# Routing rows in three parts, a shared expert that waits for its first weights only, and a bank of its own for the last output

## The diff under test

The routing weights and the routing rows of each expert are written as a rounded part (float32r) and the rest: `soft` is copied three times side by side, transposed in two groups of 32 rows times three, and the third block gets what rounding left; the rows of `route_w` arrive three times over (96 rows in place of 64), are rounded by ScalarE, and GpSimd writes the rest into the first block. A matmul over 96 rows of float32r then stands for the float32 matmul over 64. For the second pass the first four experts' rows are split during the last attention turn. The routing rows are loaded two experts ahead of their weights, on semaphores of their own. The shared expert's gate and up wait for their own weights only; its down weights are loaded after the first expert's. Its third block is halved around the one-hot matmul. The first scaling of expert weights moves behind the router. The warm-up between the routing transposes and the first front is left out, and the one behind the second pass's first front is halved (8 to 4). The last output of each pass goes to the bank of `x` (`BX`) and doesn't wait for the accumulation before.

```diff
@@ -281,9 +304,16 @@
         def route_of(q, f):
             return rw_again[f] if q == 1 and f < EARLY else rw[f]
+        def parts_of(q, f):
+            return rws_again[f] if q == 1 else rws[f]
         def loaded(q, f):
-            return 48 * (q + 1) if f < EARLY else 48
+            return 32 * (q + 1) if f < EARLY else 32
+        def routed(q, f):
+            return 16 * (q + 1) if f < EARLY else 16
         def scaled_by(q, f):
...
             def weights(q, f):
                 sp.dma_start(ew[f], expert_w[f]).then_inc(EW_IN[f], 16)
+            def routes(q, f):
+                sp.dma_start(route_of(q, f), route_w[f]).then_inc(RW_IN[f], 16)
             def scales(q, f):
-                sp.dma_start(route_of(q, f), route_w[f]).then_inc(EW_IN[f], 16)
...
@@ -381,9 +418,15 @@
             def head_decays(q):
                 sp.dma_start(hw[:, :, C_F2:], head_w[q][:, :, C_F2:C_CONV]).then_inc(S["head_g_in"], 16)
+            for f in range(2):
+                routes(0, f)
             for f in range(F):
+                if f + 2 < F:
+                    routes(0, f + 2)
                 scales(0, f)
                 weights(0, f)
+                if f == 0:
+                    sp.dma_start(shd[:, :, :], shared_down).then_inc(S["shared_down_in"], 16)
             sp.dma_start(carry[:, :], carry_in).then_inc(S["carry_in"], 16)
             sp.dma_start(wf1s, wf1).then_inc(S["small_in"], 16)
...
@@ -341,6 +372,11 @@
         def tail_bank(g):
             return pb[PR if g == 1 else TL]
+        def out_bank(q, i):
+            return pb[BX if i == PASS_STEPS[q] - 1 else BO]
         def item_bank(turn, name):
...
@@ -536,6 +580,15 @@
             constants()
+            def routes(q):
+                low = slice(0, GR)
+                for n, f in enumerate(f for i in range(PASS_STEPS[q]) for f, _, _ in experts_of(q, i)):
+                    pool.wait_ge(S["rw_hi"], F * q + n + 1)
+                    nc.gpsimd.tensor_tensor(parts_of(q, f)[low], route_of(q, f)[low], parts_of(q, f)[low].bitcast(f32),
+                                            ALU.subtract).then_inc(S["rw_lo"], 1)
+            routes(0)
             pool.wait_ge(S["ffn_over"], 1)
...
@@ -571,6 +625,12 @@
                     nc.scalar.copy(xnT[:, :, n * P:(n + 1) * P],
                                    pb[n][:, 0:W].rearrange("p (k t) -> p k t", k=KT)).then_inc(S["ln_ev"], 1)
+            def split_routes(q, i):
+                for f, _, _ in experts_of(q, i):
+                    act.wait_ge(RW_IN[f], routed(q, f))
+                    nc.scalar.copy(parts_of(q, f), route_of(q, f)).then_inc(S["rw_hi"], 1)
             def ffn(q):
...
@@ -578,6 +638,9 @@
                 cols = slice(c0 * P, c1 * P)
                 act.wait_ge(S["rt_shift"], q + 1)
                 nc.scalar.activation(lgt[:, c0:c1, 0:NE], lgt[:, c0:c1, 0:NE], ACT.Exp).then_inc(S["rt_exp"], 1)
+                if q == 0:
+                    for i in range(2):
+                        split_routes(q, i)
...
@@ -591,8 +654,10 @@
                     nc.scalar.activation(shs[m][0:mw, cols], pb[2 * m][0:mw, cols], ACT.Silu).then_inc(S["sh_silu"], 1)
                     if m == 0:
-                        act.wait_ge(S["rt_soft_tr"], q + 1)
-                        nc.scalar.copy(softT[:, cols], pb[7][0:NE, 0:(c1 - c0) * P]).then_inc(S["rt_softT"], 1)
+                        for a in range(NE // GR):
+                            act.wait_ge(S["rt_soft_tr"], 2 * q + a + 1)
+                            nc.scalar.copy(softT[a][:, cols], pb[6 + a][0:3 * GR, 0:(c1 - c0) * P]
+                                           ).then_inc(S["rt_soft_hi"], 1)
                 def spread(i):
...
                     spread(i)
                 for i in range(steps):
                     g = at + i
+                    if i + 2 < steps:
+                        split_routes(q, i + 2)
                     act.wait_ge(S["gu_full"], 3 * g + 1)
...
@@ -823,6 +890,11 @@
                         evacuate(q, name)
                     if prep and l in (1, 2):
                         softplus(q, l)
+                    if q == NQ - 1 and l == 4:
+                        act.wait_ge(S["pj_full"], ITEM_AT[NQ - 2, "v1"] + 1)
+                        for i in range(2):
+                            split_routes(1, i)
                     if l == 3:
                         act.preload_act_table_set("silu_and_others")
...
@@ -951,15 +1023,12 @@
                 def scale_weights(f):
                     dve.wait_ge(EW_IN[f], loaded(q, f))
                     w, scale = ew[f], scale_of(q, f)
                     V.tensor_tensor(w[:, C_QB:C_D1], w[:, C_QB:C_D1], scale[:, 0:384], ALU.mult)
                     V.tensor_tensor(w[64:P, C_D2:C_DQ], w[64:P, C_D2:C_DQ],
                                     scale[64:P, 384:640], ALU.mult).then_inc(S["scaled"], 1)
-                if q == 0:
-                    scale_weights(0)
                 dve.wait_ge(S["rt_flat"], q + 1)
...
@@ -976,7 +1045,17 @@
                 dve.wait_ge(S["rt_mexp"], q + 1)
                 link(V.reduce_sum(mk_, so, AX.X))
                 link(V.reciprocal(mk_, mk_))
-                V.tensor_tensor(so, so, mkb, ALU.mult).then_inc(S["rt_soft"], 1)
+                link(V.tensor_tensor(so, so, mkb, ALU.mult))
+                a0, a1 = c0 * NE // GR, c1 * NE // GR
+                V.tensor_copy(soft3[:, a0:a1], so.rearrange("p (a f) k -> p a (f k)", a=a1 - a0).unsqueeze(2)
+                              .broadcast_to([P, a1 - a0, 3, GR])).then_inc(S["rt_soft"], 1)
+                if q == 0:
+                    scale_weights(0)
+                low = slice(2 * GR, 3 * GR)
+                for a in range(NE // GR):
+                    dve.wait_ge(S["rt_soft_hi"], 2 * q + a + 1)
+                    V.tensor_tensor(softT[a][low, cols], pb[6 + a][low, 0:(c1 - c0) * P],
+                                    softT[a][low, cols].bitcast(f32), ALU.subtract).then_inc(S["rt_softT"], 1)
                 for m in range(SHT):
...
                         last = MM(pb[6][:, n * NE:(n + 1) * NE], xnT[:, kt, n * P:(n + 1) * P], gwT[:, kt, :],
                                   start=kt == 0, stop=kt == KT - 1)
                 last.then_inc(S["rt_logits"], 1)
-                def shared(m):
+                def shared(m, us=range(2)):
                     mw = min(P, ISH - m * P)
-                    for u in range(2):
+                    for u in us:
...
                     shared(m)
                 pe.wait_ge(S["rt_wd"], q + 1)
                 turned(wd, S["rt_wdt_tr"])
-                shared(SHT - 1)
+                shared(SHT - 1, [0])
                 pe.wait_ge(S["rt_wdt"], q + 1)
                 if q == 0:
...
@@ -1367,28 +1446,31 @@
                     last = MM(pb[7][:, W + (n - c0) * NE:W + (n - c0 + 1) * NE], wdT[:, n * P:(n + 1) * P], onehot[:, :],
                               start=True, stop=True)
                 last.then_inc(S["rt_flat"], 1)
+                shared(SHT - 1, [1])
                 warm(WARM_ROUTER, 6)
                 pe.wait_ge(S["rt_soft"], q + 1)
-                turned(soft.rearrange("p (n f) k -> p n (f k)", n=CHUNKS), S["rt_soft_tr"])
-                warm(WARM_SHORT, 6)
+                for a in range(NE // GR):
+                    for n in chunks:
+                        last = nc.tensor.transpose(pb[6 + a][0:3 * GR, (n - c0) * P:(n - c0 + 1) * P],
+                                                   soft3[:, n * (NE // GR) + a, :, :].rearrange("p r k -> p (r k)"), ident[:, :])
+                    last.then_inc(S["rt_soft_tr"], 1)
                 def front(i):
                     g = at + i
-                    for f, tok, col in experts_of(q, i):
-                        pe.wait_ge(EW_IN[f], loaded(q, f))
+                    pe.wait_ge(S["rw_lo"], F * q + (i + 1) * (1 + q))
                     if i >= 1:
                         pe.wait_ge(S["xe_made"], g)
                     for kt in range(KT):
                         for f, tok, col in experts_of(q, i):
                             last = MM(pb[BX][:, kt * W + col.start:kt * W + col.stop],
-                                      route_of(q, f)[:, kt * P:(kt + 1) * P], softT[:, tok], start=True, stop=True)
+                                      parts_of(q, f)[:, kt * P:(kt + 1) * P], softT[f * K8 // GR][:, tok], start=True, stop=True)
                     last.then_inc(S["x_full"], 1)
                     if i >= 1:
                         pe.wait_ge(S["we_ev"], g)
                     for f, tok, col in experts_of(q, i):
-                        last = MM(pb[BW][:, col], route_of(q, f)[:, 256:384], softT[:, tok], start=True, stop=True)
+                        last = MM(pb[BW][:, col], parts_of(q, f)[:, 256:384], softT[f * K8 // GR][:, tok], start=True, stop=True)
                     last.then_inc(S["we_full"], 1)
...
                     if i >= 1:
                         pe.wait_ge(S["aw_made"], g)
```

(67 more changed lines are left out.)

## What the kernel has to compute

```python
x = x + 0.5 * ffn(layernorm(x))       # expert layer, 8 fused experts of 8 small ones each, plus a shared expert
x = x + attention(layernorm(x))       # 16 heads, gated delta rule, 256 tokens
x = x + 0.5 * ffn(layernorm(x))       # the same expert layer again

# inside ffn, x (T, 256); flat, soft: (T, 8, 8)
scores = softmax(x @ gate_weight.T)                    # (T, 64)
topk_w, topk_idx = top_k(scores, 6)
w_dense = scatter(topk_w, topk_idx)                    # (T, 64)
flat = w_dense[:, inv_mapping]
scalar = flat.sum(-1)
soft = softmax(where(flat == 0, -1e9, flat), axis=-1)
def expert(muW, ..., w):                               # w = soft[:, f], 8 routing weights per token
    xe = x + w @ muW.T
    gate = silu(fused_linear(xe, gW, gqa, gqb, gs, w))
    up = fused_linear(xe, uW, uqa, uqb, us, w)
    return fused_linear(gate * up, dW, dqa, dqb, ds, w)
y = einsum('fth,tf->th', outs, scalar)
sh = silu(h @ sh_gate_W.T) * (h @ sh_up_W.T) @ sh_down_W.T
return y + sh
```

## The kernel as it stood

| | before |
|---|---|
| median of 3 runs | 431.59 us |
| the profiled execution's own time | 427.57 us |
| its span, slowest core (all cores 417.2 to 425.8) | 425.8 us |
| TensorE busy | 375.3 us (88%) |
| VectorE busy | 248.2 us (58%) |
| ScalarE busy | 180.4 us (42%) |
| GpSimd busy | 140.0 us (33%) |
| share of TensorE in the chain that ended last | 66% |
| TensorE busy from 26.2 to 98.4 us | 72.14 of 72.20 us |
| mean granted clock of TensorE, core 0 | 0.956 |

### Its profile

One profiled execution on the slowest core, in us unless ns is written; L12 is line 12 of the kernel. 1 busy time (PEld: TensorE's weight loads), 2 busy tenths in 40 slices (PEclk: granted clock), 3 DMA queues, 4 the chain that ended last, 5 costly groups with the idle time before them and its releaser, 6 DMA issues.

```text
span 425.8 us, 6483 instructions; the slowest of 8 cores (417.2 to 425.8 us)
## 1 busy us (share of the span) xinstructions
PE 375.3 (88%) x2210; PEld 318.4 (75%) x2210; DVE 248.2 (58%) x690; ACT 180.4 (42%) x373; POOL 140.0 (33%) x270
## 2 busy tenths in 40 slices
PE   6999999998786398799988999889988999899995
PEld 5777777776664287678887798877978878889973
DVE  4363444432556579948799487993876543434422
ACT  2031111101246974785648847388534554121110
POOL 8200000000002096655947349573397520000000
PEclk9699999999969699989999999998999999999998
DMA  7999970000006010401104020000194050000000
GB/s 162 296 315 313 336 214 8 2 0 0 2 1 152 20 25 2 136 14 52 25 2 150 1 79 22 2 0 2 29 294 197 21 143 0 2 2 0 2 0 12
DMA packets 13295, 32.28 MB, mean 76 GB/s; under 512 B 3408, under 2 KB 6864, under 8 KB 11728
## 3 DMA queue, kind: packets, MB, share of 16 engines
q1 hardware_dynamic: 13264, 31.88, 24.9%
HBM read 31.75 MB, written 0.13 MB: 75 GB/s over the span
## 4 chain that ended last, share of the span: by engine, by line
PE 66%; DVE 18%; ACT 7%; issue 4%; DMA 2%; POOL 2%; SPq 0%; ACTq 0%; POOLq 0%; DVEq 0%
PE pb L1419 7%; PE pb L1501 7%; DVE arena L1216 7%; PE pb L1529 5%; PE pb L1612 5%; PE pb L1421 4%; PE pb L1441 3%; PE pb L1385 3%; DVE arena L1166 3%; PE pb L1442 3%; PE pb L1406 3%; PE pb L1346 2%; PE pb L1315 2%; PE pb L1430 2%; DMA shd<-shared_down 2%
## 5 line engine op out<-in xcount | busy, mean ns | idle before, releaser
L527 POOL TENSOR_TENSOR arena<-arena 128x256 f32<-128x256 f32 x56 | 39.4, 724 | 68.0 <-ACT arena L734 39.1
L1216 DVE SCALAR_TENSOR_TENSOR arena<-pb,arena 128x255 f32<-128x255 f32 (+2 forms) x144 | 50.9, 426 | 9.2 <-ACT arena L674 9.2
L1501 PE MATMUL pb<-arena 128*128 128x192 f32 x224 | 50.4, 353 | 1.3 <-POOL arena L506 1.1
L1612 PE MATMUL pb<-xnT,arena 128*128 128x256 f32 (+1 forms) x192 | 39.9, 353 | 8.5 <-DVE arena L1216 8.0
L477 POOL TENSOR_TENSOR arena<-masks,arena 128x256 f32<-128x256 f32 x8 | 4.7, 614 | 121.1 <-DVE arena L1077 121.1
L503 POOL TENSOR_TENSOR arena<-arena 128x256 f32<-128x256 f32 x56 | 39.0, 696 | 14.3 <-PE pb L1501 14.3
L1501 PEld LDWEIGHTS pb<-arena 128*128 128x128 f32 x224 | 39.2, 206 | 3.2 <-POOL arena L506 2.8
L1612 PEld LDWEIGHTS pb<-xnT,arena 128*128 128x128 f32 x192 | 31.5, 192 | 13.3 <-DVE arena L1216 9.3
L1419 PE MATMUL pb<-arena 128*128 128x256 f32 (+1 forms) x192 | 39.5, 328 | 0.0
L1529 PE MATMUL pb<-arena 128*128 128x128 f32 x192 | 35.1, 303 | 4.4 <-ACT arena L628 4.1
L1529 PEld LDWEIGHTS pb<-arena 128*128 128x128 f32 x192 | 29.7, 205 | 9.7 <-ACT arena L628 9.1
(11 more groups left out here) (204 smaller groups left out, 740.1 us busy)
## 6 DMA issues: line engine op xcount, KB each, us to landing
arena<-expert_w SPq DMA_DIRECT2D x12, 1088.0 KB, 15.7
arena<-head_w SPq DMA_DIRECT2D x4, 1536.0 KB, 8.8
arena<-expert_scale SPq DMA_DIRECT2D x12, 320.0 KB, 13.3
arena<-gate_w SPq DMA_DIRECT2D x4, 514.0 KB, 3.9
arena<-out_w SPq DMA_DIRECT2D x4, 512.5 KB, 5.3
arena<-route_w SPq DMA_DIRECT2D x12, 96.0 KB, 12.2
arena<-head_w SPq DMA_DIRECT2D x4, 256.0 KB, 3.3
shw<-shared_gu SPq DMA_DIRECT2D x1, 704.0 KB, 5.7
```

The source lines that it names most:

```text
L527: nc.gpsimd.tensor_tensor(r2, r2, by.unsqueeze(3).broadcast_to([P, QH, nb, m]), ALU.mult).then_inc(S["kr_scaled"], 1)
L1216: V.scalar_tensor_tensor(out=whole, in0=shifted_in, scalar=small[:, hp, h, 4 * z + i:4 * z + i + 1], in1=whole, op0=ALU.mult, op1=ALU.add) ...
L1501: last = MM(bank[:, hh].rearrange("p z (n m) -> p z n m", m=m), krp[l % 2][:, h, :], later, start=True, stop=True)
L1612: last = MM(bank[:, (h - 2 * hh) * width:(h - 2 * hh + 1) * width], hw[:, h, c:c + P], xnT[:, kt, T - width:T], start=kt == 0, stop=kt == ...
```

## A guess before measuring

TensorE's own stream was taken to set the time where the change acts. First-pass fronts 5.4, start 2.8, last outputs 2.3 and second pass 1.3, less 0.5 for extra work, gave 11.3 us less: 420.3 us, predicted as 420, range 415.5 to 424.5.

## Timing with the edit

Run time went down by 4.7%.

The kernel after the change takes 409.92 us, the median of 4 runs, against 430.93 us of the kernel before (of 4 runs; the 431.59 us above were the median of 3); the ratio of their times is 0.9528, with a 95% interval of 0.946 to 0.9596: 4.7% faster, some 20 us. (A run of either kernel in which one die ran at a lower clock is left out of the ratio.) The forecast was 420 us with 415.5 to 424.5.

The account below looks back on a forecast made before the run.

Parts of the forecast that it names:

- One pass for the routing matmuls, first pass: First pass's turns: a front's 1.5 us falls to 0.5 to 0.7 us, 0.9 us less a turn, 5.4 us in six.
- The cost of changing the row count: First pass's fronts: about 1.5 us read as two records per float32 matmul; no term for the row count.
- 128 columns: Second pass's fronts: with moving operands of 128 columns the one-pass form is credited with 0.3 us only.
- The halved warm-up: Second pass: half of the 2.05 us of warm-up matmuls goes, 1 us.
- The start: Before the first gate matmul: 1.59 us wait and 0.9 us block go, copies cost about 1; with shorter fronts 2.8 us earlier.
- The last outputs: Last output of each pass: waits of 1.06 and 1.19 us for the accumulator bank go, 2.3 us in all.
- the forecast's fear: Both routers, every turn: new chains idle TensorE, 1.2 GHz for some microseconds, ending near 428 us; no chance of its own.
- The attention: Last attention turn: four to eight extra ScalarE copies, and GpSimd subtractions, cost about 0.5 us.

## Afterwards

### Why the prediction was right in its direction and wrong in its size

The forecast said 420 us, as 11.3 us less; measured were 409.92 us against 430.93, some 20 us less (ratio 0.9528, interval 0.946 to 0.9596). The main cause of the gain is the routing matmuls in three parts, 96 rows of float32r in place of 64 rows of float32. Put into the kernel alone, they brought it to 418.97 us (ratio 0.9688), by the ratio 13.4 us of the 20, and 10.0 of 16.5 us in the stages outside the attention. With float32 in place of float32r in the changed kernel, all else kept, it took 418.54 us. What remains is the order of work at the start (the scaling of expert weights), the last outputs and shorter warm-ups.

**One pass for the routing matmuls, first pass: right, in part by luck.** The forecast had 0.9 us a turn from the one-pass form. With float32 over the same 96 rows the turns took 70.51 us in all, with float32r 64.88 with the down weights loaded early, where they hold no waits: 5.6 us in six turns, 0.94 each. The luck is in how the number was made: the 0.9 us were the difference between the 1.5 us of a front over 64 rows and a guess of 0.5 to 0.7 us, and in that 1.5 us lay the cost of the next paragraph. A whole turn went from 9.43 to 8.10 us, 1.33 us for the 0.9 forecast.

**The cost of changing the row count: the first step that failed.** The forecast took the whole of the 1.5 us of a front (the routing matmuls of one expert) as passes and put the change of the row count at nothing. A part of it was the step from weights of 128 rows to weights of 64 and back. With nothing changed in the kernel before but zeros for rows 64 to 96, a turn went from 9.43 to 9.04 us, the first pass's turns from 74.15 to 71.81 us and the second pass by 1.4 us: 3.7 us from more rows of zeros. The trace of before points to it without a run: its first weight load for 64 rows, and the first behind them for 128, each have 0.33 us of idle time ahead of them, and no other engine ended it. With 96 rows both are gone. The Trainium skill, TensorEngine Tiling (Array Packing), section Tiling Modes, says that changing the tiling mode drains TensorE, and lists 64 rows as a mode of its own; the runs agree with it, with 9.43 us a turn for 64 rows and 9.04 for 96, though none shows that a drain is what costs.

**128 columns: the second step that failed.** For the second pass the forecast credited the one-pass form with 0.3 us for all four fronts. A front of six float32r matmuls of 128 columns took 0.70 us (372.18 to 372.88 us), where twelve float32 records had taken 1.53 us (386.38 to 387.91). Between float32 and float32r over 96 rows, the second router is 1.34 us apart; and the second turns, where neither meets a lower clock, 36.67 against 35.33 us, 1.34 us again: 2.7 us for 0.3. The 0.3 us had no row under it. The halved warm-up, forecast at 1 us, was right: 2.05 us became 1.11.

**The start: about the right size, for the wrong reason, and so by luck.** The forecast had 2.8 us from the removed wait of 1.59 us for the down weights, 0.9 us from half of the shared expert's third block and, which its sum doesn't write out, 1.3 us from two shorter fronts, less 1 us for the new copies. The first gate matmul came at 27.42 us for 30.92 (medians of the cores), 3.5 us. But with the down weights loaded early and waited for again the kernel took 410.62 us and the gate matmul came at 27.95 us, 0.5 us later, and the turns behind it were 0.7 us shorter: the wait was hidden behind others. And with the three parts alone it came at 32.27 us, later than before. There the first expert's weights were taken up at 18.18 us for 16.97 (medians of the cores), which would fit the larger routing rows loaded ahead of them; how much of the delay is this, and how much the longer chain of copy, evacuation and subtraction, no run separates. What pays is the place of the first scaling, which the forecast put at nothing, as it doesn't mention it: with it back ahead of the second softmax the gate matmul came at 31.22 us and the kernel took 412.89 us; start and first turns together were 3.1 us longer. In the core read for the forecast the scaling ended at 18.47 us and the one-hot product came at 20.41 us, so it looked free. In another core of the same execution the same weights came at 19.16 us and it was not; and with the shorter chain ahead of it, it was free in none of the eight cores: the one-hot product was there at 14.1 to 18.1 us and the router went on 0.4 to 5.5 us later, right behind the scaling.

**The last outputs: right in size; a lower clock beside them is open.** The waits of 1.06 and 1.19 us went. With the last outputs back in the common bank the kernel took 413.99 us, and the stages were 1.3 and 1.2 us longer. The second pass's turns, at 35.32 us in the core that kept its clock, took 37.01 us in seven of the eight cores: the outputs ahead of the last one ran in records of 1.06 us for 0.59 us, which is the lower level of 1.2 GHz (granted clock 0.54 from 399.85 to 403.20 us), behind 0.92 us of idle TensorE and small products. The kernel before shows the same in three of its cores, the slowest among them, whose second turns took 40.18 us against 38.86 in a core without it:

```profile
414.32 0.49 PE L1429 MATMUL pb<-arena 128*128 128x128 f32 x2 [0.93 <-DVE arena L1044]
...
417.39 1.06 PE L1441 MATMUL pb<-arena 128*128 128x256 f32 x2
```

The idle time ahead of it is the same in all kernels. With the routing matmuls in float32 none of eight cores met the lower level, with 96 rows in the kernel before none, with the three parts alone one. So the forecast's fear, that new chains leave TensorE idle more often and lower its clock, isn't borne out as it was told: a lower clock came, for 1.7 us in the median core, but behind an idle time that was there before, and what decides which cores meet it is not settled.

**The attention: not foreseen, and not settled.** It took 255.41 us for 257.23 in the median of the cores and 255.67 for 259.99 in the slowest core of either profile, though the work in it was forecast to cost 0.5 us more. The two lengths stand side by side in one execution of the kernel before. Its windows for core 0 (engine busy times with counts, then the granted clock, the share of the DMA engines and GB/s):

```profile
177.50:179.00 1.50, 0.67 (x5) 0.52 (x4) 1.50 (x5) 1.50 (x3) 1.50 (x5) 1.00 1.01 283
179.00:180.50 1.50, 0.04 (x1) 0.00 (x0) 1.50 (x5) 1.50 (x4) 1.50 (x1) 1.00 1.03 299
180.50:182.00 1.50, 1.43 (x9) 1.43 (x10) 1.39 (x3) 0.65 (x3) 1.50 (x2) 0.66 0.56 160
182.00:184.10 2.10, 2.10 (x9) 2.10 (x9) 1.01 (x4) 2.08 (x4) 1.49 (x3) 0.50 0.00 0
```

and for core 1 of the same execution:

```profile
179.00:180.50 1.50, 0.16 (x2) 0.00 (x0) 1.50 (x5) 1.50 (x4) 1.50 (x2) 1.00 0.72 184
180.50:183.10 2.60, 2.40 (x19) 2.41 (x20) 2.46 (x8) 1.87 (x5) 2.60 (x4) 1.00 0.80 260
```

In both cores TensorE idles for 0.83 and 1.54 us, with 0.68 us of products between, for the same work on VectorE; core 0 then gets half the clock, core 1 keeps the whole. Core 0 spends 259.99 us in the attention, core 1 256.47; this stretch is part of the difference. Over all eight kernels profiled the attention of a core takes from 254.8 to 263.1 us; 3 of 8 cores of before are over 259 us, 1 of after, 4 with the three parts alone, none with the down weights loaded early again. So the 1.8 us in the median cannot be put down to the change. The Trainium skill, TensorE: Matmul & The Clock Gate, section What's actually happening, says that the activity window which sets the clock runs free, so that the same kernel meets it at different places in different runs; the trace agrees, as the two cores did the same work at 1.00 and at 0.50 of the clock.

**Sum.** Medians of the cores, forecast against measured: start 2.8 and 3.5; first turns with their last output 6.5 and 8.5 (2.3 of it by the rows); attention -0.5 and 1.8; second pass 2.5 and 4.4 us (after 1.7 us were given back to the clock). That is 11.3 against 18.3 us. Missed on one side were the row count (3.7 us), the 128 columns (2.4 us), the place of the scaling (3.1 us) and the attention's 2.3 us, which may be chance; on the other stand the wait for the down weights, which brought nothing (1.6 us), and the lower clock (1.7 us). The two profiled executions differ by 17.0 us (427.57 and 410.57); the 20 us are the ratio over all runs, and the rest between them is not traced to a stage.

### What to carry to other kernels

When a small matmul looks dear, read its weight loads first: idle "issue" time ahead of a load whose row count differs from its neighbour's may be a cost of the switch, and padding with zeros to 96 rows took it away here (9.43 to 9.04 us a turn). A chain that is to be shortened must be followed on every engine's own order, and on several cores: work placed "where the engine idles anyway" that waits for a load is the new limit once the chain is shorter (3.1 us here, with the scaling). And before a wait is booked as a gain, look at which wait comes next: of the 1.59 us for the down weights 0.5 us showed at the start, and the turns behind it took 0.7 us back.

### What the runs showed of the hardware that was not expected

- Rows of zeros can make a stream of matmuls faster: 64 to 96 rows took 0.39 us off a turn and 3.7 us off the turns and the second router. A weight load for 64 or 48 rows between loads for 128 has 0.33 us of idle time ahead of it, and so has the load behind it; one for 96 rows has none.
- float32r gains at 128 columns as well as at 256: six matmuls in 0.70 us, against twelve float32 records in 1.53 us over 64 rows; with 96 rows in either form the second pass gained 2.7 us in four fronts.
- Cores of one execution that do the same work differ by over 8 us in the attention (254.76 to 263.14 us in the kernel before with 96 rows), and two cores of the kernel before were granted 1.00 and 0.50 of the clock behind the same idle stretch. With eight cores timed by the slowest, differences under 1% between kernels are better read from the stages.
